# Pacing indirect transfers beside attention, and routing ahead of it, in a two-layer transformer kernel

## The diff under test

The change moves and gates pieces; beyond the sum of squares told below, no arithmetic differs.

- The eight turns of `x` stand close together at the start. Four chunks (the first group) are normalised ahead of nominal 12, the other four from 30 on. Sqrt of the normalisation has a generator of its own.
- The sum of squares of the first two routings is no longer computed by Square on ScalarE and a reduction on VectorE: as the tokens have mean 0, it is the variance times the reciprocal deviation squared, two small VectorE operations for each chunk.
- Attention starts at nominal 36 (31 before), the first routing at 9.5 (25), the second at 56 (70), the expert blocks at 93 (110).
- The nominal step between indirect transfers grows from 1.25 to 1.8, but for the scatter of the first phase and the gather of the last.
- These spread transfers each wait until as many wide PSUM banks have been filled by TensorE as are placed ahead of the transfer in nominal time. The routings of the second loop move back with the longer gathers.

```diff
@@ class Shared
+    def in_front(self, place):
+        return sum(at < place for at in self.place.values())
@@ class Layer1Start
+        self.ss = k.sb("ls_ss", [P, N // CH], ctx=c)
...
-    STEPS = 9
+    STEPS = 11
...
     def scalar_turn(self):
...
-            yield at + 3.5
+
+    def scalar_root(self):
+        A, a = self.k.nc.scalar, self.k.act
+        for c in range(NT):
+            yield NORM_AT[c] + 1.6
             a.wait_ge(self.step, self.STEPS * c + 8)
             a.wait_ge(self.z_made, c)
             A.activation(self.rstd[:, :].unsqueeze(2), self.moments[:, :, 1:2], ACT.Sqrt, bias=self.eps).then_inc(self.rooted, 1)
     def vector_turn(self, loaded, ready):
...
-            n, at = self.STEPS * c, shared.place["x", c]
-            yield at + 1.2
+            n, at = self.STEPS * c, max(NORM_AT[c], shared.place["x", c] + 1.2)
+            yield at
...
-            yield at + 2.4
+            yield at + 0.9
...
-            yield at + 4.0
+            yield at + 2.2
...
             v.wait_ge(step, n + 9)
+            ss, var = self.ss[:, c * NC:(c + 1) * NC], self.moments[:, :, 1:2].rearrange("p n o -> p (n o)")
+            V.tensor_tensor(ss, var, self.rstd[:, :], ALU.mult).then_inc(step, 1)
+            v.wait_ge(step, n + 10)
+            V.tensor_tensor(ss, ss, self.rstd[:, :], ALU.mult).then_inc(step, 1)
@@ constants
-NORM_AT = [0.0, 4.3, 11.5, 16.0, 20.0, 24.0, 28.0, 32.0]
-ATTENTION = 31.0
+TURN_AT = [1.4 * c for c in range(NT)]
+NORM_AT = [1.2, 4.4, 7.6, 10.8, 30.0, 36.0, 42.0, 48.0]
+ATTENTION = 36.0
...
+SPREAD = 1.8
 STEP = 4.78
-MOVED = GATHER * 2 * GT
-BLOCKS = [110.0 + (STEP * NBLK + 3.0) * ph for ph in range(len(PHASES))]
+MOVED = SPREAD * 2 * GT
+BLOCKS = [93.0 + (STEP * NBLK + 3.0) * ph for ph in range(len(PHASES))]
 COMBINE = [start + STEP * NBLK + 4.5 for start in BLOCKS]
-ROUTE = [25.0, 70.0] + [COMBINE[ph] + MOVED + 4.0 for ph in range(len(PHASES) - GROUPS)]
+ROUTE = [9.5, 56.0] + [COMBINE[ph] + MOVED + 4.0 for ph in range(len(PHASES) - GROUPS)]
 SCATTER = [start + 38.0 for start in ROUTE]
-COMBINED = [c + MOVED + 3.0 for c in COMBINE]
+SCATTERS = [GATHER] + [SPREAD] * (len(PHASES) - 1)
+GATHERS = [SPREAD] * (len(PHASES) - 1) + [GATHER]
+COMBINED = [c + 2 * GT * each + 3.0 for c, each in zip(COMBINE, GATHERS)]
...
-PROJECT_AT = [8.5, 14.0] + [slot_at(x) for x in (1.6, 2.1, 2.9, 3.4, 3.9, 4.4)]
+PROJECT_AT = [11.7, 18.4] + [slot_at(x) for x in (1.6, 2.1, 2.9, 3.4, 3.9, 4.4)]
@@ class Route, scalar
-            for c in range(GC):
+            for c in range(GC if loop else 0):
...
                 A.activation(self.sq[c % 2][:, :, :], self.zt[:, first:first + NC, :], ACT.Square, scale=HID ** -0.5).then_inc(self.squared, 1)
...
+            ss = self.ss[:, :] if loop else start.ss[:, g * GT:(g + 1) * GT]
+            A.activation(self.rstd[:, :], ss, ACT.Sqrt, bias=self.eps).then_inc(self.rooted, 1)
@@ class Experts
-    def gpsimd_scatter(self):
+    def gpsimd_scatter(self, wide):
...
-                    yield SCATTER[ph] + GATHER * (2 * i + n)
+                    here = SCATTER[ph] + SCATTERS[ph] * (2 * i + n)
+                    yield here
+                    if ph:
+                        g_.wait_ge(wide.filled, wide.in_front(here))
...
-    def gpsimd_gather(self):
+    def gpsimd_gather(self, wide):
...
-                        yield COMBINE[ph] + GATHER * (2 * NC * c + NC * n + m)
+                        here = COMBINE[ph] + GATHERS[ph] * (2 * NC * c + NC * n + m)
+                        yield here
+                        if ph + 1 < len(PHASES):
+                            g_.wait_ge(wide.filled, wide.in_front(here))
```

More of the change, by code:

```diff
@@ L1258, in scalar_turn @@
         for c in range(NT):
-            at = shared.place["x", c]
-            yield at + 0.7
+            yield shared.place["x", c] + 0.7
             a.wait_ge(*shared.full("x", c))
             A.activation(self.xt[:, c * NC:(c + 1) * NC, :].rearrange("p n d -> p (n d)"), shared.bank("x", c)[:, :], ACT.Copy).then_inc(*shared.empties("x", c))
-            yield at + 3.5
+    def scalar_root(self):
+        A, a = self.k.nc.scalar, self.k.act
+        for c in range(NT):
+            yield NORM_AT[c] + 1.6
             a.wait_ge(self.step, self.STEPS * c + 8)
@@ L1498, in shared_uses @@
     for c in range(NT):
-        uses["x", c] = NORM_AT[c]
+        uses["x", c] = TURN_AT[c]
         for n, (name, after) in enumerate((("n", None), ("lat", "n"), ("q", "lat"), ("k", "lat"), ("v", "lat"))):
@@ L1524, in shared_uses @@
         if key in needs:
-            after.append(uses[needs[key]] + HELD[needs[key][0]] + {"y": 1.5, "n": 4.6}.get(key[0], 0.0))
+            after.append(uses[needs[key]] + HELD[needs[key][0]] + {"y": 1.5, "n": 0.0}.get(key[0], 0.0))
         if key[0] == "prefix":
@@ L1535 @@
     assert not _loop or COMBINED[_ph - GROUPS] < ROUTE[_ph]
-    assert SCATTER[_ph] + MOVED < BLOCKS[_ph]
+    assert SCATTER[_ph] + SCATTERS[_ph] * 2 * GT < BLOCKS[_ph]
     assert PLACE["prefix", _ph] + 7.0 < SCATTER[_ph]
@@ L1909, in scalar @@
         for ph, (loop, g) in enumerate(PHASES):
-            for c in range(GC):
+            for c in range(GC if loop else 0):
                 yield ROUTE[ph] + 1.2 * c
[L1912 to L1916, removed]
+                a.wait_ge(combined, GC * (ph - GROUPS) + c + 1)
+                a.wait_ge(self.ss_made, GC * (ph - GROUPS) + c - 1)
                 first = self.tile_first(ph) + c * NC
@@ L1919, in scalar @@
             yield ROUTE[ph] + 6.0
-            a.wait_ge(self.ss_made, GC * (ph + 1))
+            if loop:
+                a.wait_ge(self.ss_made, GC * (ph - GROUPS + 1))
+            else:
+                a.wait_ge(start.z_made, GC * (g + 1))
             a.wait_ge(self.zn_made, GC * ph)
-            A.activation(self.rstd[:, :], self.ss[:, :], ACT.Sqrt, bias=self.eps).then_inc(self.rooted, 1)
+            ss = self.ss[:, :] if loop else start.ss[:, g * GT:(g + 1) * GT]
+            A.activation(self.rstd[:, :], ss, ACT.Sqrt, bias=self.eps).then_inc(self.rooted, 1)
             for c in range(GC):
@@ L1973, in vector @@
             tile0, n, at = self.tile_first(ph), ROUTE_STEPS * ph, ROUTE[ph]
-            for c in range(GC):
+            for c in range(GC if loop else 0):
                 yield at + 1.2 * c + 0.9
-                v.wait_ge(self.squared, GC * ph + c + 1)
+                v.wait_ge(self.squared, GC * (ph - GROUPS) + c + 1)
                 V.tensor_reduce(self.ss[:, c * NC:(c + 1) * NC], self.sq[c % 2][:, :, :], AX, ALU.add).then_inc(self.ss_made, 1)
@@ L2324, in vector_combine @@
                 q = GC * ph + c
-                yield COMBINE[ph] + GATHER * 2 * NC * (c + 1) + 2.5
+                yield COMBINE[ph] + GATHERS[ph] * 2 * NC * (c + 1) + 2.5
                 v.wait_ge(self.gathered[q % 2], 16 * 2 * NC * (q // 2 + 1))
@@ L2340, in total_at @@
         ph = len(PHASES) - GROUPS + q // GC
-        latest = [max(COMBINE[len(PHASES) - GROUPS + r // GC] + GATHER * 2 * NC * (r % GC + 1) + 4.0, self.shared.place["out_p", r] + 2.0) for r in range(q + 1)]
+        latest = [max(COMBINE[len(PHASES) - GROUPS + r // GC] + GATHERS[len(PHASES) - GROUPS + r // GC] * 2 * NC * (r % GC + 1) + 4.0, self.shared.place["out_p", r] + 2.0) for r in range(q + 1)]
         return max(latest) + 0.1 * q
@@ L2449, in scalar_program @@
             k.meet(q, 2)
-            merge(start.scalar_turn(), start.scalar_project(), route.scalar(experts.combined, start), experts.scalar_turned(), experts.scalar_silu(), experts.scalar_results(), aout.scalar(), asum.scalar(), ordered=True)
+            merge(start.scalar_turn(), start.scalar_root(), start.scalar_project(), route.scalar(experts.combined, start), experts.scalar_turned(), experts.scalar_silu(), experts.scalar_results(), aout.scalar(), asum.scalar(), ordered=True)
         def vector_program():
@@ L2477, in gpsimd_program @@
             loads.start()
-            merge(experts.gpsimd_scatter(), experts.gpsimd_gather(), ordered=True)
+            merge(experts.gpsimd_scatter(wide), experts.gpsimd_gather(wide), ordered=True)
         sync_program()
```

## The program it belongs to

```python
xn = _layernorm(x)
x = x + attn(xn) + moe(xn)

def attn(x):                        # 16 heads, width 8, one k and v for all
    latent = x @ Wc_down
    q, (k, v) = latent @ Wq_up, split(latent @ Wkv_up)
    att = softmax(causal(einsum('bthd,bsd->bhts', q, k) / sqrt(8)))
    return einsum('bhts,bsd->bthd', att, v).reshape(...) @ Wc_proj

def moe(z):                         # E = 8, TOP_K = 2, LOOPS = 2
    for _ in range(LOOPS):
        z_norm = z * rsqrt(mean(z * z) + 1e-6) * norm_w
        scores = softmax(z_norm @ router_w)
        topk_vals, topk_idx = top_k(scores, 2)      # then normalised to sum 1
        mixed = sum over e of cw[:, e] * ((silu(z_norm @ w1[e]) * (z_norm @ w3[e])) @ w2[e])
        z = z + mixed
    return z
```

## Where the time went without the edit

| | |
|---|---|
| median of 3 runs | 2045.68 us (2040.28 to 2048.71) |
| the profiled execution | 2056.66 us, span 2055.3 us |
| TensorE (PE) busy | 1560.1 us, 76% |
| VectorE (DVE) busy | 1188.0 us, 58% |
| ScalarE (ACT) busy | 904.3 us, 44% |
| GpSimd (POOL) busy | 378.8 us, 18% |
| scatters (L2145), x128 | 123.1 us, 962 ns each, first 822.2, last 1657.2 us |
| gathers (L2159), x128 | 121.3 us, 948 ns each, first 1194.6, last 2038.2 us |
| software DMA queue | 8192 packets, 16.79 MB, 2.8% of 16 engines |
| mean granted TensorE clock | 0.837 |

### One profiled run, no edit

The page is one execution under the profiler, slowest core; times in us unless marked ns, Lnnn a source line. Parts: engine busy times, 40 slices in busy tenths (PEclk is TensorE's granted clock), DMA queues, the critical chain, the costliest instruction groups (busy, mean ns, idle before and its releaser), DMA issues.

```text
span 2055.3 us, 28818 instructions
## 1 busy us (share of the span) xinstructions
PE 1560.1 (76%) x10452; PEld 727.5 (35%) x10452; DVE 1188.0 (58%) x3005; ACT 904.3 (44%) x1381; POOL 378.8 (18%) x351
## 2 busy tenths in 40 slices
PE   5689889889898964474787867839858659678974
PEld 1243233233233222132344534424435334344532
DVE  4675685685685458562555645716546536466622
ACT  1256666666565741131444524415424235234553
POOL 3011121122121110614000022050230320220023
PEclk8869999999999975556889987869968779789987
DMA  5022122122222221121333333324322324333331
GB/s 191 29 76 78 60 90 75 60 87 71 69 86 74 83 68 30 45 86 62 103 113 108 112 89 95 94 73 116 110 80 80 103 77 122 91 113 104 115 88 40
DMA packets 139005, 177.06 MB, mean 86 GB/s; under 512 B 18768, under 2 KB 93136, under 8 KB 138608
## 3 DMA queue, kind: packets, MB, share of 16 engines
q1 hardware_dynamic: 130528, 158.02, 25.3%
q0 software_dynamic: 8192, 16.79, 2.8%
q10 hardware_dynamic: 144, 0.40, 0.1%
HBM read 133.34 MB, written 41.81 MB: 85 GB/s over the span
## 4 chain that ended last, share of the span: by engine, by line
PE 55%; DVE 19%; issue 9%; ACT 9%; another core or an unknown queue 7%; DMA 1%; SPq 1%; DVEq 0%; POOL 0%; ACTq 0%
PE ax_sums L1739 6%; PE sh_bank L2223 5%; PE m_up L469 4%; PE m_sums L486 4%; DVE wide L1683 4%; PE wide L1761 4%; PE wide L1652 4%; PE sh_bank L2234 3%; PE sh_bank L2254 3%; ACT m_act_h L509 3%; DVE am_top L1688 2%; PE m_sums L497 2%; PE rw_bank L711 2%; ACT ax_prob L1793 2%
## 5 line engine op out<-in xcount | busy, mean ns | idle before, releaser
L1793 ACT ACTIVATE ax_prob<-wide 128x1024 f32<-128x1024 f32 (+1 forms) x320 | 299.5, 938 | 410.3 <-PE wide L1761 115.9
L509 ACT ACTIVATE m_act_h<-m_up,const 128x1024 f32<-128x1024 f32 x256 | 278.5, 1112 | 200.7 <-PE m_up L469 200.1
L1683 DVE CUSTOM_DVE_ANT_0 wide<-wide,const 128x384 f32<-128x384 f32 (+3 forms) x512 | 238.4, 518 | 179.5 <-PE wide L1652 91.3
L1688 DVE TENSOR_REDUCE am_top<-wide 128x2 f32<-128x1024 f32 x128 | 156.4, 1223 | 186.9 <-PE wide L1652 120.4
L2159 POOL DMA_INDIRECT x<-slot_results,mr_slots x128 | 121.3, 948 | 729.6 <-DMA slot_results<-m_y 507.0
L1652 PE MATMUL wide<-al_ks,al_qs 48*128 48x512 bf16 (+3 forms) x768 | 133.6, 375 | 104.4 <-DVE am_top L1688 32.6
L1739 PE MATMUL ax_sums<-ax_prob,al_vs 128*32 128x512 f32 (+3 forms) x1536 | 189.1, 569 | 10.1 <-ACT ax_prob L1793 9.4
L2223 PE MATMUL sh_bank<-m_tok,m_wt 128*128 128x128 f32 x624 | 134.4, 327 | 80.4 <-issue 60.0
L1761 PE MATMUL wide<-al_qs,al_ks 51*128 51x512 bf16 (+3 forms) x768 | 129.2, 362 | 75.8 <-ACT ax_prob L1793 59.6
L555 POOL TENSOR_TENSOR m_prod<-m_prod 128x512 f32<-128x512 f32 x64 | 89.2, 1396 | 512.9 <-DVE m_prod L525 512.9
L2145 POOL DMA_INDIRECT slot_tokens<-mr_zn,mr_slots x128 | 123.1, 962 | 324.7 <-DVE mr_slots L2101 286.9
(11 more groups left out here) (295 smaller groups left out, 2207.6 us busy)
## 6 DMA issues: line engine op xcount, KB each, us to landing
m_wt<-in_experts SPq DMA_DIRECT2D x156, 384.0 KB
m_share<-shares SPq DMA_DIRECT2D x128, 256.0 KB
m_rows<-slot_tokens SPq DMA_DIRECT2D x156, 64.0 KB
slot_results<-m_y SPq DMA_DIRECT2D x156, 64.0 KB
stack<-mp_part SPq DMA_DIRECT2D x48, 128.0 KB
m_terms<-stack SPq DMA_DIRECT2D x64, 96.0 KB, 2.0
qstack<-ap_qpart SPq DMA_DIRECT2D x48, 128.0 KB
al_qs<-qstack SPq DMA_DIRECT2D x32, 192.0 KB, 3.9
```

Of the source, the lines that this page charges most:

```text
L509: A.activation(self.act_h[:, slot, :, :], self.up[u][:, :, :], ACT.Gelu, bias=self.w("b1", 4 * half + ep, 4 * half + ep + 1)).then_inc(sel ...
L1683: p = V.tensor_tensor_reduce(tile[:, x, first:first + n], tile[:, x, first:first + n], self.w("later_s", TILE - n, TILE), -1.0, 3e38, ALU. ...
L1688: V.tensor_reduce(top[:, 2 * a:2 * a + 2, blk], tile[:, :, 0:n], AX, ALU.max, negate=True).then_inc(*wide.empties("max", i, m))
L1793: A.activation(dst, src, ACT.Exp, scale=SCALE).then_inc(*wide.empties("sum", i, u))
```

## Forecast, written ahead of the run

TensorE's work, busy 36.75 of 40 us in an undisturbed stretch, was taken as the bound there, broken by bursts of indirect transfers. 2045.7 - 70 (pacing) - 4 (shorter start) gave about 1972 us, range 1928 to 2015.

## Timing with the edit

The kernel now needs 8.3% less time.

The changed kernel takes 1878.47 us (median of 4 runs, 1873.88 to 1881.20) against 2047.20 us for the kernel before in the same comparison: a ratio of 0.917, 95% interval 0.915 to 0.919.

What follows compares the result with a forecast made beforehand.

Steps and rivals of the forecast that it cites:

- The main cause: In bursts of 32 indirect transfers on GpSimd the other engines stand still; pacing three scatters and three gathers gives about 70 us.
- the size of the loss: Beside the bursts TensorE lacks 91 us, or 99 us of wall time, of which about 70 us would come back.
- five windows: Windows with bursts where TensorE lacks 14.2, 27.2, 12.9, 27.6 and 9.4 us against 36.75 us busy in an undisturbed one.
- seven tenths: Share of the 99 us of wall time lost beside bursts that the pacing was counted on to regain, about 70 us.
- one transfer in 2.3 us: Expected spacing in the three paced scatters and three paced gathers, instead of one transfer in 1.26 us.
- The reason why the engines stand still: Beside GpSimd's bursts, fetches of instructions and other transfers were said to queue behind the burst; no separate size given.
- The start of layer 1: No squares and sums in the first two routings, and routing ahead of attention: about 4 us gained.
- later ends of the spread transfers: Nothing on the path was to wait for them, as expert blocks of the next phase lie behind; no size given.
- The rival: Each indirect transfer costs the others the same however far apart; nothing gained, later routings delayed, about 2062 us; slower 0.06.
- The rule that a stalled attention stops the burst: Each paced transfer waits until attention has come to its place, so stalled attention stops the burst stalling it; no separate size.

## Looking back

### Why the prediction was wrong

**The main cause, which was right.** Bursts of indirect transfers from GpSimd, one every 1.26 us, bring TensorE, VectorE and ScalarE almost to a halt, and spreading them gives that time back. That bursts cost time and that distance gives it back was the ground of the forecast. With the waits on score tiles taken out of the changed kernel and all else kept it took 2053.1 us, as much as the kernel before (ratio 1.0015). With the pacing alone put into the kernel before it took 1885.1 us (ratio 0.918), the same within the intervals as the whole change (0.917). The pacing is the gain.

**The step that failed: the size of the loss.** I took the idle time of TensorE in five windows of 40 us, 91 us, made 99 us of wall time of it, and counted on seven tenths, 70 us, for a whole gain of 74 us where 169 were measured. Set against the changed kernel without its waits, the stretches with a spread scatter are 28 to 35 us shorter and those with a spread gather 22 to 25 us: 165 us for the six. Two things were wrong with the term:

- The windows left out almost half of the transfers. My five windows hold 103 of the 192 transfers that the change spreads. They leave out the scatter of the second phase altogether, and half of each gather, as a gather comes as two bursts of 16, with 16 to 20 us between. The main windows that I left out, in the kernel before (length, busy us and instructions of PE, PEld, DVE, ACT and POOL, granted clock, DMA share, GB/s):

```profile
900.00:940.00 40.00, 24.06 (x130) 9.02 (x128) 20.87 (x57) 9.98 (x13) 19.53 (x21) 0.66 0.37 111
940.00:980.00 40.00, 18.34 (x99) 8.81 (x99) 9.94 (x26) 10.80 (x21) 11.10 (x12) 0.66 0.19 60
...
1220.00:1260.00 40.00, 30.62 (x174) 15.87 (x173) 21.04 (x58) 13.31 (x25) 15.08 (x16) 0.79 0.35 101
...
1500.00:1540.00 40.00, 28.12 (x167) 14.24 (x165) 21.59 (x77) 10.89 (x21) 15.10 (x16) 0.75 0.32 93
...
1740.00:1780.00 40.00, 26.89 (x217) 14.10 (x209) 20.46 (x71) 14.08 (x28) 12.31 (x13) 0.91 0.41 117
```

  Against the 36.75 us of an undisturbed window TensorE lacks 12.7, 18.4, 6.1, 8.6 and 9.9 us in them: 56 us, or 61 us of wall time in the same way. With these my own count gives about 160 us, near the 165 measured. This is an estimate and rather a high one, as TensorE is busy for only 33.09 us in the window right behind the second scatter (980 to 1020 us), which has no transfer.
- Seven tenths was a guess without a row. All of it came back, as nearly as these runs can tell. I thought of a slowdown in proportion to the traffic, so that transfers spread over more time would go on costing. The runs show a far steeper change. With a memset of 0.54 us between the transfers, one started every 1.67 us and the kernel took 1875.2 us (ratio 0.912); with a memset of 0.14 us, one every 1.27 us or so, it took 2059.7 us (ratio 0.9997). Between these two distances lies the whole gain. No run has a distance between them, so where the loss sets in, and how sharply, is not known.

I had also expected one transfer in 2.3 us. Measured from first to last transfer the waits gave one in 1.8 to 2.5 us for the three scatters and one in 2.1 to 2.2 us for the three gathers. That step held, and 1.67 us was enough.

**The reason why the engines stand still was read wrongly.** I took it for other transfers and fetches of instructions that queue behind the burst's data. A burst with a quarter of the bytes in each transfer took 2040.3 us in its one run, no better than whole rows. And the transfers of other queues are not late. Here is the timeline of the kernel without waits within its third scatter:

```profile
1319.41 1.22 PE L2246 MATMUL sh_bank<-m_tok,m_wt 128*128 128x128 f32 x4
...
1320.43 0.72 PE L2277 MATMUL sh_bank<-m_wt,m_hid 128*128 128x128 f32 x4
...
1321.08 0.39 PE L1672 MATMUL wide<-al_ks,al_qs 48*128 48x512 bf16 x2
...
1321.40 0.71 PE L2257 MATMUL sh_bank<-m_tok,m_wt 128*128 128x128 f32 x4
...
1322.70 0.39 PE L1781 MATMUL wide<-al_qs,al_ks 51*128 51x512 bf16 x2 [0.59 <-issue]
1328.68 0.39 ACT L2316 ACTIVATE m_act<-sh_bank 128x256 f32<-128x256 f32 x1 [6.04 <-remote]
1334.32 0.28 ACT L2325 ACTIVATE m_y<-sh_bank 128x128 f32<-128x128 f32 x1 [5.25 <-remote]
1334.62 0.32 SPq L2219 DMA_DIRECT2D slot_results<-m_y  x1
...
1337.85 1.23 DVE L1708 TENSOR_REDUCE am_top<-wide 128x2 f32<-128x1024 f32 x1 [18.10 <-remote]
...
1339.13 0.61 PE L1672 MATMUL wide<-al_ks,al_qs 48*128 48x512 bf16 x2 [16.04 <-issue]
...
1347.70 0.42 DVE L2341 TENSOR_TENSOR m_hid<-m_act,sh_bank 128x256 f32<-128x256 f32 x1 [8.30 <-remote]
...
1352.59 1.02 ACT L1813 ACTIVATE ax_prob<-wide 128x1024 f32<-128x1024 f32 x1 [18.00 <-remote]
```

TensorE ended five results, and these are the instructions that read them:

| result of TensorE, ended at | read by, from | later by |
|---|---|---|
| first product of an expert block, 1320.63 | ScalarE, 1328.68 | 8.0 us |
| result of the block before, 1321.15 | ScalarE, 1334.32 | 13.2 us |
| scores for the maximum, 1321.47 | VectorE, 1337.85 | 16.4 us |
| second product of the expert block, 1322.11 | VectorE, 1347.70 | 25.6 us |
| scores for the exponential, 1323.09 | ScalarE, 1352.59 | 29.5 us |

The second of them also waits for a store that SyncE had issued at 1309.44, before the burst, and whose queue moved nothing between 1322 and 1334 us; the fourth also needs an instruction of VectorE itself that ended at 1339.40, so that it is 8.3 us late beyond that. The others wait for nothing else that was not long done. The DMA queues of the same kernel, packets, MB and share of 16 engines, from 1325 to 1335 us:

```profile
q0 software_dynamic: 255, 0.52, 15.6%
```

and from 1334 to 1338 us:

```profile
q1 hardware_dynamic: 370, 0.38, 37.0%
q0 software_dynamic: 64, 0.13, 10.0%
```

The 16 DMA engines were idle for 84% of the first stretch, with nothing of another queue in it; as soon as SyncE had issued, its queue moved 370 packets in the 4 us beside the burst. So the data paths are open, and the engines start late on inputs long made. The Trainium skill, DMA: Bandwidth & Descriptors, section SWDGE vs HWDGE vs iDMA, says that a DMA engine has separate queues for the transfers that GpSimd feeds and for those of the hardware, and goes round them in turn. The trace agrees, as the 370 packets moved in the same 4 us as 64 of the burst. The Trainium skill, SBUF — State Buffer, section SBUF: two separate sides, has only VectorE and GpSimd contend for a port among the engines; by that rule ScalarE's idle 18.00 us are not of that kind.

What the late starts have in common is an order. In the table ScalarE and VectorE take up TensorE's results in just the order in which TensorE ended them, and ever later. Within one engine that is the order of its list, and a late start delays what stands behind it. Across the two nothing in the lists asks for it: ScalarE was free from 1334.60 on, and its scores were taken up only at 1352.59, behind the older product that VectorE took up at 1347.70. The other direction is prompt here: SyncE starts 0.02 us after ScalarE has ended (1334.60), and TensorE 0.05 us after VectorE has (1339.08). So it is not every start that is held up in this burst, but the starts that wait for TensorE. The third scatters of the kernel before and of the kernel with a quarter of the bytes show the same order. It is not a rule for all bursts: in the first scatter of the changed kernel, a burst too, TensorE itself starts late on a bank that VectorE had left:

```profile
836.29 0.46 DVE L1703 CUSTOM_DVE_ANT_0 wide<-wide,const 128x256 f32<-128x256 f32 x1
...
843.60 0.50 PE L1672 MATMUL wide<-al_ks,al_qs 48*128 48x384 bf16 x2 [8.68 <-remote]
```

That is 6.9 us after VectorE's end. Late starts also outlast a burst by some us: in the last gather, whose last transfer starts at 1835.39, ScalarE starts at 1841.54, after its 19.59 us of idle time.

This reads like news of finished work (semaphore updates) that is served in order and too slowly at one transfer in 1.26 us. That is an argument and not shown: the ends of matmuls are modelled in a trace, so the matmuls themselves may have ended late. Against a shortage of instructions speak the common order over two engines, and that no packet of an instruction queue moved between 1322 and 1351 us. Which it is stays open.

**The start of layer 1 gave nothing that can be measured, where I gave it 4 us.** Without the waits the first scatter began at 790.6 us instead of 822.2, yet the time was the same (ratio 1.0015, 0.999 to 1.004). Between the pacing alone and the whole change the first scatter is 33 us earlier (832.4 and 799.3), the last gather only 20 us (1816.5 and 1796.3), and the end 9 us (1888.6 and 1879.9), less than the 15 us over which the runs of the pacing alone spread. Attention's work is the same, and as the expert blocks end earlier, more of it is left for the end, behind the last gather, which is still a burst: from that gather's first transfer on TensorE had 160 matmuls of the sums of attention left in the whole change and 120 in the pacing alone. From there to the end the whole change took 84 us and the pacing alone 72 us.

**What held.** Nothing waited for the later ends of the spread transfers: the longest wait of TensorE for scattered rows was 2.2 us, and of VectorE for gathered ones 0.4 us. The rival, in which each transfer costs the others the same however far apart, was wrong: at a distance of 1.67 us it costs them nothing that the windows show (TensorE busy 48.76 of 54 us). The rule that a stalled attention stops the burst is true of the code but not needed; a fixed gap did as well (1875.2 us).

### What to carry to other kernels

When several engines have idle times of 5 to 20 us that end "remote" beside a run of indirect transfers, and the DMA engines are mostly idle too, suspect the rate of the transfers before their volume, and put distance between them on GpSimd: the cheapest test is a memset ahead of each one. When a loss is to be priced, measure it between two landmarks (the first transfers of two bursts) and not in windows of fixed length, and check that the windows or stretches hold every transfer. To learn what is late, write down when each input was made and who made it: an order that runs over several engines says more than the idle times. Time won ahead of a stretch whose work is fixed may come back only as more work after it.

### What the runs showed of the hardware that was not expected

- The cost of indirect transfers of 128 rows to the other engines changes steeply with their distance: one in 1.27 us cost 28 to 35 us for a scatter of 32 transfers, one in 1.67 us nothing visible. In the third scatter of the changed kernel the waits gave one in 1.84 us on average, but with twos and threes 1.27 us apart, so a short distance alone does no harm.
- A quarter of the bytes (4.21 MB instead of 16.79 MB) at the same rate changed nothing: 2040.3 us in one run.
- In a burst, ScalarE and VectorE started 8 to 30 us after TensorE had ended their inputs, in TensorE's order, while 84% of the DMA engines' time was free; there SyncE and TensorE followed ScalarE and VectorE within 0.1 us. In another burst TensorE was 6.9 us late behind VectorE.
